# Output biases of two attention stages added by VectorE instead of TensorE, with some late work moved and two narrow counts in another type

**Trace summary.** How to read it: one execution, slowest core, us unless ns; L and a number is a source line. 1 busy time by engine, 2 the same in 40 slices (tenths; PEclk the granted TensorE clock), 3 DMA queues, 4 the chain that set the end, 5 groups by cost and what they waited for, 6 DMA issues and landing times. The chain is left out here.

```text
span 2515.3 us, 48217 instructions
## 1 busy us (share of the span) xinstructions
PE 2191.0 (87%) x14652; PEld 1822.2 (72%) x14653; DVE 1389.8 (55%) x2760; ACT 875.6 (35%) x1752; POOL 719.8 (29%) x587
## 2 busy tenths in 40 slices
PE   4058996399999999999999999999978898699898
PEld 2054754298998988989988989899865665589854
DVE  8976836156565564555554655656646655443322
ACT  1033523133333333333333333333333342353232
POOL 6001000404325423523351353245014010217232
PEclk9998955699999999999999999999989998699999
DMA  3006241212223213322231232133231000005232
GB/s 75 1 2 189 88 157 64 55 35 73 69 63 84 75 52 76 81 58 72 73 79 55 64 83 70 54 81 84 70 114 42 1 1 1 5 8 189 94 116 79
DMA packets 168706, 171.91 MB, mean 68 GB/s; under 512 B 74909, under 2 KB 151557, under 8 KB 167069
## 3 DMA queue, kind: packets, MB, share of 16 engines
q1 hardware_dynamic: 89820, 115.17, 14.7%
q0 software_dynamic: 78656, 53.66, 9.2%
HBM read 93.64 MB, written 75.65 MB: 67 GB/s over the span
## 5 line engine op out<-in xcount | busy, mean ns | idle before, releaser
L1193 PE MATMUL mo_ps<-mo_w_hi,mo_g_hi 128*128 x1536 | 464.7, 303 | 8.0 <-DVE mo_y L1470 7.9
L1462 DVE TENSOR_TENSOR mo_g_lo<-mo_ps,mo_g_hi 128x512 fp32r<-128x512 f32 x384 | 265.4, 691 | 369.2 <-ACT mo_g_hi L1272 369.2
L1102 POOL DMA_INDIRECT mx_sorted<-h,mo_place x192 | 259.3, 1351 | 634.3 <-issue 518.1
L1193 PE MATMUL mo_ps<-mo_w_lo,mo_g_hi 128*128 x1536 | 433.0, 282 | 0.0
L1193 PE MATMUL mo_ps<-mo_w_hi,mo_g_lo 128*128 x1536 | 432.7, 282 | 0.0
L1267 ACT ACTIVATE mo_g<-mo_g 128x512 f32<-128x512 f32 x384 | 242.8, 632 | 530.4 <-DVE mo_g L1457 529.7
L1457 DVE TENSOR_TENSOR mo_g<-mo_ps,mo_b 128x512 f32<-128x512 f32 x384 | 264.7, 689 | 216.3 <-PE mo_ps L1175 207.9
L1114 POOL DMA_INDIRECT mo_y_rows<-my_sorted,mo_place x168 | 230.7, 1373 | 370.6 <-issue 287.6
L1175 PE MATMUL mo_ps<-mo_w_hi,mo_x_hi 128*128 x768 | 305.7, 398 | 7.5 <-issue 6.5
L1175 PE MATMUL mo_ps<-mo_w_hi,mo_x_lo 128*128 x768 | 304.7, 397 | 0.0
L1175 PE MATMUL mo_ps<-mo_w_lo,mo_x_hi 128*128 x768 | 301.8, 393 | 3.0 <-issue 3.0
(11 more groups left out here) (400 smaller groups left out, 3387.5 us busy)
## 6 DMA issues: line engine op xcount, KB each, us to landing
mo_x<-mx_sorted SPq DMA_DIRECT2D x192, 128.0 KB, 3.3
my_sorted<-mo_y SPq DMA_DIRECT2D x192, 128.0 KB
mo_w_lo<-in_mo_w_dram SPq DMA_DIRECT2D x4, 2048.0 KB, 14.6
mx_sorted<-la_zeros SPq DMA_DIRECT2D x2, 3072.0 KB
x_sorted<-la_zeros SPq DMA_DIRECT2D x1, 4626.0 KB
ex_x<-x_sorted SPq DMA_DIRECT2D x36, 128.5 KB, 2.1
h_sorted<-la_zeros SPq DMA_DIRECT2D x1, 4608.0 KB
ex_h_rows<-h_sorted SPq DMA_DIRECT2D x36, 128.0 KB, 2.0
```

What stands on the lines that cost most here:

```text
L1102: gp.indirect_dma_start(x_sorted[grp], bass.IndirectOffsetOnAxis(ap=place[:, grp, k, t:t + 1].bitcast(U32), axis=0), row_of(grp, t), None) ...
L1193: mm = pe.matmul(ps[:, Y, 256 * s:256 * s + D], gs[:, hf, 128 * f:128 * f + 128], w2[part][:, ds(e, 1), HF * hf + f, :].rearrange("p o d - ...
L1462: v.tensor_tensor(g_lo[:, hf, :], ps[:, TURN + hf, :], g_hi[:, hf, :].bitcast(F32), ALU.subtract).then_inc(lo_ok, 1)
```

**Timings so far.**

| what | before |
|---|---|
| time, median of 3 runs | 2517.55 us (2516.77 to 2520.48) |
| the profiled execution's own time | 2517.12 us |
| its span in the profile | 2515.3 us |
| PE busy | 2191.0 us (87%) |
| DVE busy | 1389.8 us (55%) |
| ACT busy | 875.6 us (35%) |
| POOL busy | 719.8 us (29%) |

**Reference program.**

```python
def _L0_attn_ref(x, Wq, bq, Wk, bk, Wv, bv, Wo, bo, ln_g, ln_b):
    ...
    out = (out - mu) * jax.lax.rsqrt(var + EPS) * ln_g + ln_b
    return out @ Wo.T + bo

def _more_forward(x, Wg, bg, W1, b1, W2, b2):
    for r in range(R):                       # R = 4, E = 4 experts, TOPK = 2
        logits = flat @ Wg[r] + bg[r]
        vals, idx = jax.lax.top_k(logits, TOPK)
        ...

def _L1_attn_ref(x, Wq, bq, Wk, bk, Wv, bv, Wg, bg, Wo, bo, gamma, beta):
    ...
    normed = (retained - mu) * jax.lax.rsqrt(var + LN_EPS) * gamma + beta
    G = jax.nn.sigmoid(x @ Wg + bg)
    return normed * G @ Wo + bo

h = h + _L0_attn_ref(_layernorm(h, axis=-1), ...)
h = h + _L0_ffn_ref(_layernorm(h, axis=-1), ...)
h = h + _L1_attn_ref(_layernorm(h, axis=-1), ...)
```

**Patch.** Both `b_o` are now added to `h` by VectorE ahead of the products: in the linear attention in two halves of 12 chunks, between the projections; in the retention for the first 12 chunks while sequence 0 is under way, and for the late ones three at a time behind their normalisation. The matmuls with `ones` are gone. In VectorE's order of the retention, the late moments and normalisations stand ahead of the addition of an earlier sequence, and the joins behind the second state. The block of `n2` issues two gathers instead of six, and the retention the other 22. The two count matmuls of the mixture take `fp32r` operands instead of `f32`.

```diff
 # linear attention, TensorE
                 for k in range(KC):
-                    pe.matmul(ps[0:CHUNK, RING + t % RING, 0:D], x_s[:, t % RING, k, :], w_o[:, k, :], start=(k == 0), stop=False)
-                pe.matmul(ps[0:CHUNK, RING + t % RING, 0:D], ones[0:1, :], b_o[0:1, :], start=False, stop=True).then_inc(o_mult, 1)
+                    mm = pe.matmul(ps[0:CHUNK, RING + t % RING, 0:D], x_s[:, t % RING, k, :], w_o[:, k, :],
+                                   start=(k == 0), stop=(k == KC - 1))
+                mm.then_inc(o_mult, 1)
 # linear attention, VectorE, behind each third of the projections
                 if n >= 1:
                     sum_q(n - 1)
+                if n < 2:
+                    half = h[:, NT // 2 * n:NT // 2 * (n + 1), :]
+                    v.tensor_tensor(half, half, b_o[:].unsqueeze(1).broadcast_to([CHUNK, NT // 2, D]), ALU.add).then_inc(bias_added, 1)
...
+            v.wait_ge(bias_added, 2)
             AHEAD = 6
 # mixture, TensorE
-                chosen = rank[:, 1].rearrange("p t e -> p (t e)")
-                pe.matmul(ps[0:CHUNK, GL, COUNT_AT:COUNT_AT + EXPERTS * GT], early[:], chosen, start=True, stop=True)
-                pe.matmul(ps[0:CHUNK, GL, SUM_AT:SUM_AT + EXPERTS * GT], ones[:], chosen, start=True, stop=True).then_inc(counted, 1)
+                pe.wait_ge(early_ok, 1)
+                by_pair = chosen[:].rearrange("p t e -> p (t e)")
+                pe.matmul(ps[0:CHUNK, GL, COUNT_AT:COUNT_AT + EXPERTS * GT], early_r[:], by_pair, start=True, stop=True)
+                pe.matmul(ps[0:CHUNK, GL, SUM_AT:SUM_AT + EXPERTS * GT], ones[:], by_pair, start=True, stop=True).then_inc(counted, 1)
 # gathers of the late rows, GpSimd
-    def gather(self, n):
-        for t in range(n * NCH, (n + 1) * NCH):
+    def gather(self, chunks):
+        for t in chunks:
...
             decay_rows(0)
-            for n in range(1, LATE_B):
-                late.gather(n)
+            late.gather(range(1, GT))
...
-                      lambda g: late.gather(0))
+                      lambda g: late.gather(range(1)))
 # retention, TensorE
                     for m in range(KC):
-                        pe.matmul(ps[0:CHUNK, MISC, D * (j % 2):D * (j % 2) + D], zg[:, b % 2, m, at_tile(j)], w_o[:, m, :],
-                                  start=(m == 0), stop=False)
-                    mm = pe.matmul(ps[0:CHUNK, MISC, D * (j % 2):D * (j % 2) + D], ones[0:1, :], b_o[0:1, :], start=False, stop=True)
+                        mm = pe.matmul(ps[0:CHUNK, MISC, D * (j % 2):D * (j % 2) + D], zg[:, b % 2, m, at_tile(j)], w_o[:, m, :],
+                                       start=(m == 0), stop=(m == KC - 1))
                 mm.then_inc(wo_mult, 1)
 # retention, VectorE
-        LATE_JOINS = {0: (0, 1), 1: (2,), 2: (3,)}
+        LATE_JOINS = {0: (0,), 1: (2,), 2: (3,)}
...
             def add(b, part):
                 v.wait_ge(wo_mult, b * 2 + part + 1)
+                v.wait_ge(bias_added, 1 + max(b - LATE_B + 1, 0))
...
+            def add_bias(first, n):
+                rows = h[:, first:first + n, :]
+                v.tensor_tensor(rows, rows, b_o[:].unsqueeze(1).broadcast_to([CHUNK, n, D]), ALU.add).then_inc(bias_added, 1)
+
             def late_normal(b):
...
+                v.wait_ge(late_rows_ok, n * NCH + NCH)
+                add_bias(b * NCH, NCH)
...
                 if b >= 1:
                     centre(b - 1)
+                if LATE_B <= b + 2 < B:
+                    late_normal(b + 2)
+                if b in LATE_UNITS:
+                    late_moments(LATE_UNITS.index(b))
                 if b >= 2:
                     add(b - 2, 0)
                 if b >= 3:
                     stats(b - 3)
-                if b in LATE_UNITS:
-                    late_moments(LATE_UNITS.index(b))
-                if LATE_B <= b + 2 < B:
-                    late_normal(b + 2)
                 for r in range(RG):
                     mask(b, 1, r)
                 keep_state(b, 1)
+                if b == 0:
+                    add_bias(0, GT)
+                for n in LATE_JOINS.get(b, ()):
+                    join(n)
                 if b >= 1:
                     take_var(b - 1)
...
                 if b >= 1:
                     normal(b - 1)
-                for n in LATE_JOINS.get(b, ()):
-                    join(n)
+                if b == 0:
+                    join(1)
```

More of the change, by code:

```diff
@@ L612, in linear_attention @@
         var_ready, root_done, n_ok, n_turned = sem("var_ready"), sem("root_done"), sem("n_ok"), sem("n_turned")
-        n_t_ok, o_mult, h_ok, ones_ok = sem("n_t_ok"), sem("o_mult"), sem("h_ok"), sem("ones_ok")
+        n_t_ok, o_mult, h_ok, bias_added = sem("n_t_ok"), sem("o_mult"), sem("h_ok"), sem("bias_added")
         k_inv_ok, zero_ok, zeroed = sem("k_inv_ok"), sem("zero_ok"), sem("zeroed")
@@ L616, in linear_attention @@
         zeros = sb("zeros", [128, D + 1])
-        ones = sb("ones", [1, CHUNK])
         ps = ctx.enter_context(nc.psum_tensor("la_ps", [128, 8, 512], F32))
@@ L652, in _ @@
             g.memset(zeros[:], 0.0).then_inc(zero_ok, 1)
-            g.memset(ones[:], 1.0).then_inc(ones_ok, 1)
             with g.Fori(0, NT // 2) as i:
@@ L742, in project_row @@
                 for k in range(KC):
-                    pe.matmul(ps[0:CHUNK, RING + t % RING, 0:D], x_s[:, t % RING, k, :], w_o[:, k, :], start=(k == 0), stop=False)
-                pe.matmul(ps[0:CHUNK, RING + t % RING, 0:D], ones[0:1, :], b_o[0:1, :], start=False, stop=True).then_inc(o_mult, 1)
-            pe.wait_ge(ones_ok, 1)
+                    mm = pe.matmul(ps[0:CHUNK, RING + t % RING, 0:D], x_s[:, t % RING, k, :], w_o[:, k, :],
+                                   start=(k == 0), stop=(k == KC - 1))
+                mm.then_inc(o_mult, 1)
             for t in range(2):
@@ L971, in recursive_mixture @@
                                                          given.keep)
-        ones = sb("ones", [CHUNK, CHUNK])
+        ones, early_r = sb("ones", [CHUNK, CHUNK], F32R), sb("early_r", [CHUNK, CHUNK], F32R)
+        chosen = sb("chosen", [CHUNK, GT, EXPERTS], F32R)
         lg = sb("lg", [CHUNK, GT, EXPERTS])
-        rank = sb("rank", [CHUNK, 4, GT, EXPERTS])
+        rank = sb("rank", [CHUNK, 3, GT, EXPERTS])
         cw = sb("cw", [CHUNK, GT, EXPERTS])
@@ L991, in recursive_mixture @@
         loaded, bias_loaded = given.loaded, sem("bias_loaded")
+        early_ok = sem("early_ok")
         ones_ok, dve, var_ready, root_done = sem("ones_ok"), sem("dve"), sem("var_ready"), sem("root_done")
@@ L1248, in _ @@
             nc.scalar.sqrt(small[:, 1, :], small[:, 0, :]).then_inc(root_done, 1)
+            act.wait_ge(loaded, 16 * 7)
+            nc.scalar.copy(early_r[:], early[:]).then_inc(early_ok, 1)
             def keep_rows(ex, b):
@@ L1308, in _ @@
                 v.sem_inc(s, n)
-            v.memset(ones[:], 1.0).then_inc(ones_ok, 1)
+            v.memset(ones[:].bitcast(F32), 1.0).then_inc(ones_ok, 1)
             c = Chain(v, dve)
@@ L1360, in choose @@
                 c.wait()
-                v.tensor_scalar(rank[:, 1], rank[:, 0], 2.0, None, ALU.is_lt).then_inc(hot_ok, 1)
+                v.tensor_scalar(chosen[:], rank[:, 0], 2.0, None, ALU.is_lt).then_inc(hot_ok, 1)
                 yield
-                c.step(v.tensor_scalar(rank[:, 2], rank[:, 0], 0.0, None, ALU.is_equal))
-                c.step(v.tensor_scalar(rank[:, 3], rank[:, 0], 1.0, None, ALU.is_equal))
+                c.step(v.tensor_scalar(rank[:, 1], rank[:, 0], 0.0, None, ALU.is_equal))
+                c.step(v.tensor_scalar(rank[:, 2], rank[:, 0], 1.0, None, ALU.is_equal))
                 v.wait_ge(hot_ok, ex + 1)
                 c.wait()
-                c.step(v.tensor_tensor(rank[:, 0], rank[:, 1], lg[:], ALU.mult))
+                c.step(v.tensor_tensor(rank[:, 0], chosen[:].bitcast(F32), lg[:], ALU.mult))
                 c.wait()
@@ L1420, in set_places @@
                 for k in range(2):
-                    c.step(v.tensor_tensor((rank[:, 0], lg[:])[k], so_far.rearrange("p (e t) -> p t e", e=EXPERTS), rank[:, 2 + k], ALU.mult))
+                    c.step(v.tensor_tensor((rank[:, 0], lg[:])[k], so_far.rearrange("p (e t) -> p t e", e=EXPERTS), rank[:, 1 + k], ALU.mult))
                 c.wait()
@@ L1442, in weigh @@
                 for k in range(2):
-                    c.step(v.tensor_tensor((rank[:, 0], lg[:])[k], rank[:, 2 + k], cw[:], ALU.mult))
+                    c.step(v.tensor_tensor((rank[:, 0], lg[:])[k], rank[:, 1 + k], cw[:], ALU.mult))
                 c.wait()
@@ L1583, in gather @@
                                                   bass.IndirectOffsetOnAxis(ap=self.place[:, 1, k, t:t + 1].bitcast(U32), axis=0)
-                                                  ).then_inc(self.gathered[n], 16)
+                                                  ).then_inc(self.gathered[t // NCH], 16)
```

(3 more changed lines are left out.)

**Estimate beforehand.** TensorE was taken to pace the linear attention's last part, a barrier the retention's start, and an engine relay the retention. 18.5 + 7 + 6.5 + 5 + 3 - 3 + 2 = 39 us less gave 2478.5 us, range 2466 to 2492.

**Outcome.** Run time went down by 3.0%.

The changed kernel takes 2442.0 us (median of 4 runs, 2440.31 to 2447.18) against 2517.16 us of the kernel before in the same comparison. The ratio is 0.9703, with a 95% interval of 0.9685 to 0.9721, so it is 75 us faster: the direction that was forecast, but nearly twice the size, and outside the stated range.

A forecast was written before the change was run, and what follows sets the result against it.

The forecast's parts named there:

- linear attention: bias products off TensorE: Linear attention's output part: each chunk's bias matmul holds TensorE 1.12 us; 24 chunks give 26.9 us, 25 taken as gain.
- linear attention: additions between the projections: VectorE's block between the projections: two additions of 3.4 us each, counted nearly in full as 6.5 us of cost.
- normalisation's block: four gathers less: End of the normalisation's block: the wait for GpSimd's queue should go with two gathers in place of six, 7 us less.
- retention: all terms: Retention: tail products 6.5 us, other products 5 us and late work 3 us less, addition during sequence 0 3 us more.
- counts (the mixture's length): Count matmuls of the mixture: about 2 us less over eight phases.
- what is left per chunk stays longer than VectorE's and ScalarE's work: Linear attention's output part: TensorE still sets the pace without the bias matmul, so its 1.12 us a chunk is gained.
- The late work in the retention: Retention: late work placed in VectorE's waits, 3 us less.
- The bias in the retention: Retention: 6.5 us less in the tail; 18 other chunks' products cost 10 us, half taken as gain, 5 us.
- VectorE's addition at sequence 0: Retention during sequence 0: the 12-chunk bias addition takes 3.4 us, of which 3 us more.
- The tail: Retention's tail: six chunks of the last two sequences lie on the path, 1.12 us per bias matmul, 6.5 us less.

**Why the direction was right and the size wrong.**

**The main cause.** The one-row bias products of the linear attention did not only take 1.12 us a chunk; with them in the stream TensorE ran its whole output part at the lower of its two clock levels (1.2 GHz, granted 0.50) although it was busy for 81.82 of 85.10 us. Without them the clock went to 2.4 GHz and the part took 44.9 us. With as many products, as wide, over 111 rows in place of one row, the kernel before fell from 2520 to 2471.7 us, its output part to 47.0 us. With the one-row products put back into the linear attention alone, the changed kernel took 2474.7 us, its output part 85.0 us at 0.50 again. So this place gave about 33 us: 40.2 us in the output part, less 7 us in the projections. The retention gave as much again, 33.0 us: about 15 us by the new order of VectorE's late work, about 5 us by the products of its steady stretch, 11.1 us in its tail and 1.9 us by chance in its opening. Of the 36 us by which the gain exceeded the forecast, 15 us lie in the output part and 21.5 us in the retention.

One-row products did not pull a high clock down: with them put back into the retention alone, its 187.7 us of steady work kept a granted clock of 1.00. In the output part the clock had already fallen while TensorE was idle (5.34 us before the part's first matmul, 5.25 us in the changed kernel), and with the one-row products it did not rise again.

The Trainium skill ("TensorE: Matmul & The Clock Gate", Part 1: The HAM clock gate) says that the clock is set by how busy TensorE has lately been. The trace here does not agree as far as the profile's busy time goes: 81.82 of 85.10 us busy at 0.50 with one-row products, 35.30 of 36.00 us busy at 0.94 with 111 rows. The measurement decides.

**The sum, step by step.**

| step of the prediction | forecast, us | measured, us |
|---|---|---|
| linear attention: bias products off TensorE | -25 | -40.2 |
| linear attention: additions between the projections | +6.5 | +7.0 |
| normalisation's block: four gathers less | -7 | -7.2 |
| retention: all terms | -11.5 | -33.0 |
| counts (the mixture's length) | -2 | -2.8 |

The mixture took 1455.6 to 1458.4 us in five traces with the narrow counts and 1459.1 and 1460.7 us in two with the old ones; the gathers' block took 10.0 to 11.1 us in five traces with two gathers and 17.2 and 17.7 us in two with six. No run changed the gathers or the counts alone.

The gathers' 7 us came as forecast, but the wait for them did not go: in all seven traces the next block starts 6.1 to 7.2 us after the last gather's end. With four gathers less that end only comes earlier, so that 0.8 to 1.7 us are left behind the block's last copy in place of 7.6 and 8.2 us. Behind the same normalisation ahead of the linear attention, which has no gathers beside it, 0.3 us are left.

The two additions between the projections took 3.52 and 3.35 us and cost 7.0 us, as forecast. The forecast put them where TensorE already idles on full banks, which the trace before does not show: its idle time there was 0.63 us, ended by GpSimd's copy. With the additions TensorE waited 1.93 and 3.95 us for VectorE's reads of a bank.

**The step that failed first** is that, in the linear attention's output part, what is left per chunk stays longer than VectorE's and ScalarE's work. It took the matmuls' durations from a stretch at the lower clock and kept them, so 2.27 us were to be left of 3.39 us. Measured were 1.06 us, and VectorE became as busy as TensorE. From the first normalised row to VectorE's last statistics the part fell from 83.6 to 29.2 us, by 54.4 us: 26.9 us are the 24 products at 1.12 us, the other 27.5 us, by subtraction, the faster clock for what remained. With 111-row products kept in the stream the same stretch took 39.6 us, so the clock alone gave 44.0 us and the removal of what the products then cost 10.4 us.

**A wait that the prediction did not have** took part of this back. The block now ends with SyncE's queue: the last two of its stores stand behind weight loads and take 9.02 and 9.54 us to issue (0.24 and 0.23 us before), and the next block starts 15.73 us after VectorE's last work, where it started 1.40 us after it. About 14 us of the 54 were lost there. That the stores hold the end is read from the trace; moving them was not tried.

**The late work in the retention was mis-sized.** Moving VectorE's joins, moments and normalisations of the 12 late chunks was priced at 3 us, as time that VectorE saves by working while it waits. Putting them back into the old order cost the changed kernel 17.7 us of retention (269.2 against 251.5 us), 15.3 us of them between the first sequence's state and the last one's: 2.2 us for the joins, whose gain the kernel's times do not set apart from chance, and 13.1 us for the late moments and normalisations. With the bias products on TensorE in both kernels, the new order shortened the same stretch by 14.5 us (202.2 to 187.7). The late work stood between the scores and the masks, so the state came late, TensorE waited for it (3.10 us in place of 1.39 us at one sequence), and over its next products the granted clock was 0.54 in place of 1.00, which made four of their records 2.42 us long in place of 1.28. The wait and the lower clock were left out of the price. These 12 us are the largest part of the 21.5 us that the forecast missed in the retention.

**The bias in the retention** was mis-sized too. Of the products in the steady stretch half were taken to be hidden behind VectorE, 5 us of 10. With the one-row products put back into the retention alone the kernel took 2461.6 us, and the steps from sequence to sequence that hold 15 of them grew by 9.8 us, so next to none were hidden; the two steps ahead of them fell by 4.3 us without VectorE's addition at sequence 0, which was priced at 3 us and took 3.35 us. The tail was forecast at 6.5 us, as six products, and measured at 11.1 us (65.4 to 54.3 us). It holds nine products, of which two took 0.61 us and seven 1.12 us. In the kernel before, products over 111 rows in place of one already brought it to 57.9 us at a granted 0.73 in place of 0.61, so most of this too was the clock.

**What stays open.** The two parts of the retention do not add up. Taking the products out gave 15.3 us in the old order and 22.5 us in the new one. 4.4 us of that difference lie in the tail, which with products and new order took 69.3 us at 0.55: there all nine products ran at the lower clock, in the kernel before seven of nine. Why the clock fell earlier there was not isolated. Another 2 us lie in the opening stretch (15.0 us in the changed kernel's trace, 17.0 us with the products put back into the linear attention alone, which leaves the retention the same), so they are chance. Nor is it shown what about a one-row product keeps the clock low: in the test with 111 rows the number of rows and the operand, a unit matrix in place of ones, changed together.

**What to carry to other kernels.**

When a stretch shows TensorE busy without a break and a granted clock of 0.50, its matmul durations are no base for what is left after a cut; first ask which products in the stream go with the low clock. Giving a one-row product 111 rows of a unit matrix is a cheap test, and here, in both attentions, it was worth 48 us by itself. Work that an engine does between a result and the next engine's need costs that engine's wait as well, so put it where the first engine waits anyway; and when a stage shrinks, look at what else ends its block, the stores on a queue above all.

**What the runs showed of the hardware that was not expected.**

- 24 one-row products among 48 of 128 rows and the transposes went with a granted clock of 0.50 for 85 us of nearly unbroken matmuls; the same stream with 111 rows in their place had 0.94 over 36 us. A clock that was high stayed so with them: 1.00 over 187.7 us of the retention that hold 15.
- Where TensorE waited 3.10 us for one state, the clock granted to its next products was 0.54; where it waited 1.39 us, 1.00.
- Stores of 444 KB issued behind weight loads of 2048 KB held SyncE's queue: 9.02 and 9.54 us for the issue of the last two, at 186 GB/s over 318 to 372 us, where they took 0.24 and 0.23 us in the kernel before.
- Behind gathers on GpSimd the next block started 6.1 to 7.2 us after the last gather's end in seven traces, with six gathers in the block as with two: 7.6 and 8.2 us after the block's last copy with six, 0.8 to 1.7 us with two, 0.3 us in a like block with none.
